# A fused decoder layer on eight cores: first rstd by Ln and Exp on ScalarE, zero fills as ScalarE copies, a limit that is constant, the last item in halves, squares on GpSimd, and a new order

## The chip, the cores and the metric

The kernel runs on the 8 cores of one Trainium2 chip. Every core does the same program on its own 4 of the 32 batch items, with no exchange between cores. The metric is the device time of the slowest core in microseconds (us), as the median of several runs. One core has TensorE (PE, with its weight loads PEld), VectorE (DVE), ScalarE (ACT), GpSimd (POOL) and SyncE (SP); each works through its own list of instructions in order, and semaphores hold an instruction until what it needs is there.

## The reference, cut to what matters

```python
x = x + attn(layernorm(x))        # x: 32 items of 128 tokens x 128
x = x + xattn(layernorm(x), ctx)  # queries from x, keys and values are ctx itself
x = x + ffn(layernorm(x))
# attn: a second layernorm with gamma, beta; 16 heads of 8; token q sees k with q-32 <= k <= q;
#       softmax, product with v, W_out, plus its own input
# xattn: 16 heads of 8, all 128 context tokens seen, softmax
def act_quant(x):                 # per token
    scale = 127.0 / clip(max(abs(x)), EPS)
    return clip(round(x * scale), -128, 127) / scale
# ffn: g, u = act_quant(x) @ wq_gate.T, act_quant(x) @ wq_up.T   (128 -> 512)
#      h = square(relu(g)) * u;   y = act_quant(h) @ wq_down.T   (512 -> 128)
# wq_*: weights rounded to -1, 0, 1 times their mean absolute value
```

## The kernel before

The order of all work is one text, `ORDER_TEXT` (line 47). Each word is a step, a part, an item and the PSUM banks (8 in all) that it fills: `s1.0.1@4567` is step s1, part 0, item 1, into banks 4 to 7. Every engine runs the words whose step it has, in the order of the text (`run`, L137 and after). A step into a bank waits (`is_free`) until the bank's last occupant has been read. So the text decides both the order on each engine and which readers hold a bank.

The steps of an item, by stage. **Self-attention:** sstats (mean and variance, DVE), spow (the first rstd, POOL: a multiply-add and a `pow`), z (normalise, DVE), zT (transpose, PE), xn (ACT), projections qp, k0 or kp, and v (PE, taken by ACT as qtake, ktake, vtake). k0 is the key projection of item 0 alone, whose masked copies for four heads sk1 makes on DVE straight from PSUM; the keys of items 1 to 3 go through kp, ktake and sk2 on POOL. s1 makes the scores of a band (first 16 matmuls that write the mask, then 16 for the products), smax their row maxima (DVE), snT, sntake and sneg add the negative maxima into the second, transposed scores s2; sexp (ACT, two halves), spv (products with v), stake, sOT, snorm, sOn, sonT, sP, x1 (the sum). sbase prepares what x1 adds, on POOL. **Cross-attention** has the same steps with c: xstats, xpow (POOL), xq, cT, cqtake, c1, cmax, cnT, cntake, cneg, c2, cexp, cpv, ctake, cOT, cnorm, x2 (POOL; for the last item lx2 on DVE). **Feed-forward:** fstats, fpow (rstd on POOL), centre, fmax, great (maximum times rstd, at least EPS), inv, fac, shift (ACT; for the last item lshift on DVE), xqT, xqtake, gate, up, relu and square (ACT), gated (times up, DVE), hmax, hgreat, hinv, hfac, hshift, hT, htake, dn, yscale (POOL), y, store. fprod is five small POOL instructions that make scales from great. warm is a matmul of zeros with no reader.

At the start DVE sets zeros and masks, POOL fills the borders of s_v and c_v (`surround`, L331 to L333), SP issues all loads in the order x item 0, w1, x items 1 to 3, w2, c_kT, c_kn, and ACT loads its function table with a scrap Exp (L451). wsum (DVE, 128x1536) waits for w2.

Lines that the text uses: L451 scrap Exp, L358 first rstd, L858 z, L567 seen (the mask, broadcast by PE), L693 warm, L579 mask and L592 products of s1, L718 v, L386 sk2, L392 ck1 (the keys of the cross stage, POOL), L619 c1, L498 the exponentials, L883 reciprocal in snorm and cnorm, L949 lshift, L529 relu, L534 square, L956 gated, L961 hmax, L968 hgreat, L984 hshift of the last item, L779 hT, L788 dn, L990 y, L817 the copy `copies`, L838 a 128x1 product of weight means.

Of the kernel before, what the change touches and what calls it, by code (L numbers as in the profile page):

```python
# [52 lines left out]
wcross.0.0@0 ck1.0.0 qtake.0.2 s1.0.1@4567 wmean.0.0 sexp.1.0 sk2.0.2 spv.0.0@1 smax.0.1 spv.1.0 sk2.0.3 smax.1.1
s1.0.2@2345 stake.0.0 wround.0.0 s1.0.3@6701 smax.0.2 wround.1.0 smax.1.2 sOT.0.0@2 wround.2.0 snT.0.1@3 snorm.0.0
sntake.0.1 snT.0.2@4 v.0.1@5 wround.3.0 sntake.0.2 v.0.2@3 smax.0.3 vtake.0.1 wround.4.0 sOn.0.0@2 smax.1.3 vtake.0.2
s2.0.1@4567 sonT.0.0 ck1.1.0 ck1.2.0 sneg.0.1 wround.5.0 s2.0.2@2301 sexp.0.1 wround.6.0 wround.7.0 sexp.1.1 spv.0.1@4
wround.8.0 sneg.0.2 snT.0.3@5 sbase.2.2 spv.1.1 sexp.0.2 sP.0.0@6 ck1.3.0 stake.0.1 x1.0.0 spv.0.2@2 xstats.0.0
sntake.0.3 sexp.1.2 sOT.0.1@3 xpow.0.0 s2.0.3@6745 snorm.0.1 xq.0.0 spv.1.2 sOn.0.1@3 stake.0.2 cT.0.0@0 sneg.0.3
cqtake.0.0 sonT.0.1 sOT.0.2@2 sexp.0.3 sP.0.1@3 snorm.0.2 x1.0.1 sOn.0.2@2 sexp.1.3 xstats.0.1 c1.0.0@0167 xpow.0.1
sonT.0.2 spv.0.3@4 cmax.0.0 spv.1.3 sP.0.2@5 stake.0.3 cmax.1.0 c2.0.0@2301 sOT.0.3@4 xq.0.1 cnT.0.0@6 x1.0.2 cT.0.1@7  # L60
cntake.0.0 snorm.0.3 cqtake.0.1 cneg.0.0 xstats.0.2 c1.0.1@6745 cexp.0.0 xpow.0.2 cexp.1.0 cmax.0.1 cpv.0.0@2
sOn.0.3@3 sonT.0.3 cpv.1.0 cmax.1.1 c2.0.1@0167 ctake.0.0 xq.0.2 cOT.0.0@4 sP.0.3@5 cnorm.0.0 cnT.0.1@2 cT.0.2@3
cntake.0.1 x1.0.3 x2.0.0 cqtake.0.2 cneg.0.1 xstats.0.3 c1.0.2@4523 fstats.0.0 cexp.0.1 xpow.0.3 centre.0.0 fpow.0.0
fmax.0.0 cexp.1.1 cmax.0.2 cpv.0.1@0 cpv.1.1 cmax.1.2 c2.0.2@6745 ctake.0.1 great.0.0 xq.0.3 cnT.0.2@2 fprod.0.0
cOT.0.1@3 cntake.0.2 inv.0.0 cT.0.3@0 fac.0.0 cneg.0.2 cnorm.0.1 cqtake.0.3 shift.0.0 cexp.0.2 x2.0.1 c1.0.3@0123
fstats.0.1 cexp.1.2 centre.0.1 fpow.0.1 cpv.0.2@6 cmax.0.3 xqT.0.0@7 xqtake.0.0 cpv.1.2 cmax.1.3 gate.0.0@7 ctake.0.2
c2.0.3@4501 relu.0.0 fmax.0.1 square.0.0 cnT.0.3@7 great.0.1 cOT.0.2@6 inv.0.1 fprod.0.1 cntake.0.3 fac.0.1 up.0.0@2
# [60 lines left out]
def build(nc, x, ctx_k, ctx_t, w_first, w_second, out):  # L128
    with ExitStack() as stack:
# [19 lines left out]
        def is_free(eng, step, g):  # L149

            for was, item, part in BEFORE[step, g]:
                if was == "kp":
                    eng.wait_ge(emptied["kp"], item)
# [880 lines left out]
```

## Time and profile before

| | before |
|---|---|
| median of 3 runs (lowest, highest) | 71.43 us (70.88, 71.49) |
| the profiled execution's own time | 70.36 us |
| its span, slowest core; all cores | 68.5 us; 68.0 to 68.5 us |
| PE, DVE, ACT, POOL busy | 81%, 67%, 57%, 52% of the span |

The span runs from the first to the last instruction of the slowest core (core 5). The chain that ended last is 38% PE, 23% DVE, 17% POOL and 10% ACT. A busy time is an average over three stages of different character: the start to about 14 us, the attention stages to about 50 us, where PE is nearly always busy, and the feed-forward tail, where DVE and ACT are.

### The profile page before, as it was taken

To read this page: it belongs to the slowest core of one execution; us is meant where nothing else is said; L and a number is where in the kernel's file an instruction comes from. 1 tells how busy PE (TensorE), PEld (TensorE's weight loads), DVE (VectorE), ACT (ScalarE), POOL (GpSimd) and SP (SyncE) were. 2 spreads that over 40 slices of the span, in tenths; PEclk is the share of its full clock that TensorE was granted. 3 is DMA by queue.
4 is the path that set the end of the run, shared out by engine and by line. 5 is a ranking of instruction groups with operands and counts; after the bars stand their busy time and mean duration, and the time that the engine had idled before them with its cause. 6 is when DMAs were issued, how large, how long until landed. Compare 5 with 4: busy or idle time off the path is not lost.

```text
span 68.5 us, 2594 instructions; the slowest of 8 cores (68.0 to 68.5 us)
## 1 busy us (share of the span) xinstructions
PE 55.3 (81%) x1052; PEld 34.3 (50%) x1052; DVE 46.2 (67%) x130; ACT 38.9 (57%) x76; POOL 35.9 (52%) x101
## 2 busy tenths in 40 slices
...
DMA packets 2091, 2.25 MB, mean 33 GB/s; under 512 B 160, under 2 KB 1824, under 8 KB 2080
## 3 DMA queue, kind: packets, MB, share of 16 engines
...
q14 instruction: 3, 0.02, 0.1%
HBM read 1.84 MB, written 0.26 MB: 31 GB/s over the span
## 4 chain that ended last, share of the span: by engine, by line
PE 38%; DVE 23%; POOL 17%; ACT 10%; issue 8%; DVEq 0%; POOLq 0%
PE psum L671 8%; DVE c_neg L872 5%; PE psum L609 5%; PE psum L628 3%; PE psum L619 3%; POOL s_rstd L368 3%; POOL s_rstd L358 3%; ACT hidden L534 3%; ACT hidden L542 2%; PE psum L779 2%; PE psum L684 2%; PE psum L592 2%; DVE hidden L956 2%; PE psum L788 2%; DVE s_neg L872 2%
## 5 line engine op out<-in xcount | busy, mean ns | idle before, releaser
L872 DVE TENSOR_REDUCE c_neg<-psum 128x8 bf16<-128x1024 f32 x8 | 9.4, 1218 | 1.9 <-PE psum L619 1.9
L498 ACT ACTIVATE s_exp<-psum 128x1024 f32<-128x1024 f32 x8 | 8.1, 1034 | 1.9 <-PE psum L648 1.9
L498 ACT ACTIVATE c_exp<-psum 128x1024 f32<-128x1024 f32 x8 | 7.7, 1017 | 0.7 <-PE psum L648 0.7
L872 DVE TENSOR_REDUCE s_neg<-psum 128x8 bf16<-128x512 f32 x8 | 5.1, 685 | 1.9 <-PE psum L592 1.9
L671 PE MATMUL psum<-c_exp,c_v 128*32 128x128 f32 x128 | 5.2, 278 | 0.7 <-ACT c_exp L498 0.5
L671 PEld LDWEIGHTS psum<-c_exp,c_v 128*32 128x32 f32 x128 | 3.1, 109 | 4.3 <-ACT c_exp L498 3.4
L348 POOL TENSOR_SCALAR c_var<-c_mv 128x1 f32<-128x1 f32 x4 | 0.8, 191 | 8.0 <-DVE c_mv L844 7.9
L619 PE MATMUL psum<-c_k,c_q 32*128 32x512 f32 x32 | 4.6, 637 | 0.3 <-DVE c_o L885 0.2
L671 PE MATMUL psum<-s_exp,s_v 128*32 128x128 f32 x128 | 4.7, 277 | 0.1
L628 PE MATMUL psum<-c_q,c_k 32*128 32x128 f32 x128 | 4.7, 283 | 0.0
L609 PE MATMUL psum<-s_q,s_k 32*128 32x128 f32 x128 | 4.7, 283 | 0.0
L693 PE MATMUL psum<-zeros 128*128 128x512 bf16 x13 | 4.7, 455 | 0.0
L779 PE MATMUL psum<-ident,hidden 128*128 128x128 f32 x16 | 2.9, 307 | 2.2 <-ACT hidden L542 2.2
L895 DVE TENSOR_TENSOR x<-psum,base 128x128 f32<-128x128 f32 x4 | 1.1, 284 | 5.1 <-PE psum L739 5.1
L609 PEld LDWEIGHTS psum<-s_q,s_k 32*128 32x128 f32 x128 | 3.9, 186 | 0.9 <-issue 0.9
L628 PEld LDWEIGHTS psum<-c_q,c_k 32*128 32x128 f32 x128 | 3.9, 186 | 0.8 <-DVE c_neg L872 0.8
L458 ACT ACTIVATE xnT<-psum,w 128x128 f32<-128x128 f32 (+1 forms) x3 | 1.5, 493 | 4.7 <-PE psum L701 4.7
L505 ACT COPY s_oT<-psum 128x256 f32<-128x256 f32 x4 | 1.5, 372 | 4.6 <-PE psum L671 4.6
L671 PEld LDWEIGHTS psum<-s_exp,s_v 128*32 128x32 f32 x128 | 3.2, 109 | 1.7 <-ACT s_exp L498 1.0
L592 PE MATMUL psum<-s_k,s_q 32*32 32x256 f32 x128 | 3.8, 445 | 0.3 <-POOL s_k L386 0.3
L779 PEld LDWEIGHTS psum<-ident,hidden 128*128 128x128 f32 x16 | 1.8, 150 | 3.4 <-issue 2.3
L436 POOL TENSOR_TENSOR x<-c_o,x 128x128 f32<-128x128 f32 x3 | 1.4, 453 | 3.7 <-DVE c_o L885 3.7
(141 smaller groups left out, 141.7 us busy)
## 6 DMA issues: line engine op xcount, KB each, us to landing
...
```

The costliest lines, as they stand in the source:

```text
L358: G.tensor_tensor(s_rstd[:, 0, items], s_var[:, 0, items], minus_half[:, 0:len(each_of(p))], ALU.pow)\
L368: G.tensor_tensor(s_rstd[:, 1, items], s_var[:, 1, items], minus_half[:, 0:len(each_of(p))], ALU.pow)\
L498: nc.scalar.activation(exp[:, g % EXPS, 2 * half:2 * half + 2, :], two_banks(scores, g, half), ACT.Exp, scale=SCALE).then_inc(emptied[scor ...
L534: nc.scalar.activation(hidden[:, g, :], hidden[:, g, :], ACT.Square).then_inc(h_squared, 1)
L592: last = mm(bank("s1", g, i)[by_head(c, BLOCK), 0:HPC * SEEN], s_q[rows, queries], s_k1[rows, g, :, first:first + SEEN], start=False, stop ...
L609: mm(bank("s2", g, i)[:, by_head(j, S)], s_k1[rows, g, j, :], s_q[rows, token(g)], start=False, stop=False, skip_group_check=True)
L619: last = mm(bank("c1", g, i), c_q[rows, g, :], c_k1[rows, :, token(g)], start=True, stop=True, skip_group_check=True)
L628: mm(bank("c2", g, i)[:, by_head(j, S)], c_k1[rows, j, token(g)], c_q[rows, g, :], start=(j == 0), stop=False, skip_group_check=True)
L671: last = mm(to[VC * two:VC * (two + 1), by_head(i, S)], v[:, g].rearrange("p h c -> p (h c)")[:, first:first + VC], exp[:, g % EXPS, 2 * i ...
L693: mm(bank("warm", i), zeros[:, 0:128], zeros[:], start=True, stop=True, skip_group_check=True)
L779: last = tr(bank("hT", g)[:, at], hidden[:, g, at], ident[:])
L872: V.tensor_reduce(neg[:, g, 2 * half:2 * half + 2, 0:HPC], two_banks(name, g, half)[:, :, 0:HPC * width] .rearrange("p i (j k) -> p i j k" ...
```

## The change

It does these things. The first rstd (spow) is Ln and then Exp on ScalarE in place of POOL; ACT loads one function table by hand that holds both. Two loads (w1 and c_kT) are issued by ACT in place of SP, ahead of the table. The zero borders of s_v and c_v are ACT copies from `zeros`; POOL keeps the ones. Item 1's keys go the way of item 0's (k0 and sk1, `EARLY` = 2). The mask of s1 takes 4 matmuls over all 128 rows and 4 over the first block in place of 16. In the quantiser of the feed-forward input the limit becomes a constant, so that inv, fac and shift no longer wait for rstd; great moves to POOL as a sixth instruction of fprod, hgreat as a second one of yscale. Squares of items 0 to 2 are POOL products of 128x512. The last item (3) has its negative maxima added in two halves (lnT, lntake, lneg), its mean from the accumulated sum of lx2, its relu, square and gating in halves, its hshift, transposes, htake and dn in halves. The order text is new, with 20 warm matmuls in place of 13: eight at the start, twelve in the tail.

The diff, cut to its core, indented less:

```diff
+EARLY = 2
...
-const.0.0 negs.0.0 const.1.0 slots.0.0 slots.1.0 fill.0.0 sstats.0.0 seen.0.0@0 warm.0.0@7 fill.1.0 seentake.0.0
...
+const.0.0 warm.0.0@7 negs.0.0 fill.0.0 warm.1.0@7 slots.0.0 sfill.0.0 warm.2.0@7 slots.1.0 const.1.0 warm.3.0@7
...
-sp.dma_start(w1[:], w_first).then_inc(w1_in, 16)
...
-sp.dma_start(c_kT[:], ctx_t).then_inc(kT_in, 16)
...
-def surround(v, signal):
-    G.memset(v[:].rearrange("p b h c -> p (b h) c")[:, :, VALUES:2 * VALUES], 0.0).then_inc(signal, 1)
-    G.memset(v[:, :, H, 0:VALUES], 0.0).then_inc(signal, 1)
-    G.memset(v[:, :, 0:H, HD:HD + 1], 1.0).then_inc(signal, 1)
...
+    G.memset(s_v[:, :, 0:H, HD:HD + 1], 1.0).then_inc(v_set, 1)
+    G.memset(c_v[:, :, 0:H, HD:HD + 1], 1.0).then_inc(c_set, 1)
+    G.memset(minus_round[:], -ROUND).then_inc(rounds_set, 1)
+    G.memset(plus_round[:], ROUND).then_inc(rounds_set, 1)
+    G.memset(ones[:], 1.0).then_inc(rounds_set, 1)
...
-def sstats(p, i):
-    items = items_of(p)
-    pool.wait_ge(s_stats, N_STATS * GROUPS[p][1])
-    G.tensor_scalar(s_var[:, 0, items], s_mv[:, items, 1], 1.0 + EPS, EPS * EPS, ALU.mult, ALU.add)\
...
+    pool.wait_ge(f_maxed, g + 1)
+    pool.wait_ge(f_powed, g + 1)
+    G.tensor_scalar(sm[:, 0:1], sm[:, 8:9], f_rstd[:, g, 0:1], EPS, ALU.mult, ALU.max).then_inc(f_great, 1)
...
-    G.tensor_scalar(sm[:, 7:8], sm[:, 6:7], 127.0, 0.0, ALU.mult, ALU.add).then_inc(f_scaled, 1)
+    G.tensor_scalar(sm[:, 7:8], sm[:, 6:7], 127.0, 1.0 / EPS, ALU.mult, ALU.mult).then_inc(f_scaled, 1)
...
+def square(g, i):
+    pool.wait_ge(emptied["gate"], g + 1)
+    G.tensor_tensor(hidden[:, g, :], hidden[:, g, :], hidden[:, g, :], ALU.mult).then_inc(h_squared, 1)
 def y_scale(g, i):
+    pool.wait_ge(h_maxed, g + 1)
+    G.tensor_scalar(h_small[:, g, 1:2], h_small[:, g, 0:1], f_small[:, g, 6:7], EPS, ALU.mult, ALU.max)\
+        .then_inc(h_great, 1)
     pool.wait_ge(h_great, g + 1)
...
-act.wait_ge(half_set, 1)
-nc.scalar.activation(table_scrap[:], minus_half[:, 0:1], ACT.Exp).then_inc(table_in, 1)
+act.dma_start(w1[:], w_first).then_inc(w1_in, 16)
+act.dma_start(c_kT[:], ctx_t).then_inc(kT_in, 16)
+nc.scalar.preload_act_table_set("natural_log_exp_and_others")
+def surround(v, signal):
+    def step(g, i):
+        if i == 0:
+            act.wait_ge(zeros_set, 1)
+            nc.scalar.copy(v[:].rearrange("p b h c -> p (b h) c")[:, :, VALUES:2 * VALUES],
+                           zeros[:, 0:1].unsqueeze(2).to_broadcast([128, B * (H + 1), VALUES])).then_inc(signal, 1)
+            nc.scalar.copy(v[:, :, H, 0:VALUES],
+                           zeros[:, 0:1].unsqueeze(2).to_broadcast([128, B, VALUES])).then_inc(signal, 1)
...
+def spow(p, i):
+    items = items_of(p)
+    if p == 0:
+        act.wait_ge(eps_set, 2)
+    act.wait_ge(s_stats, N_STATS * GROUPS[p][1])
+    nc.scalar.activation(s_var[:, 0, items], s_mv[:, items, 1], ACT.Ln, bias=eps_s[:, 0:1], scale=1.0 + EPS)\
+        .then_inc(s_powed, 1)
+    act.wait_ge(s_powed, 2 * p + 1)
+    nc.scalar.activation(s_rstd[:, 0, items], s_var[:, 0, items], ACT.Exp, scale=-0.5).then_inc(s_powed, 1)
...
+        act.wait_ge(filled[scores], g + 1 + (half if scores == "c2" and g == LAST else 0))
...
-def square(g, i):
-    act.wait_ge(emptied["gate"], g + 1)
-    nc.scalar.activation(hidden[:, g, :], hidden[:, g, :], ACT.Square).then_inc(h_squared, 1)
+def last_relu(g, half):
...
+def last_square(g, i):
+    act.wait_ge(emptied["gate"], LAST + 1)
+    nc.scalar.activation(hidden[:, LAST, FF // 2:FF], hidden[:, LAST, FF // 2:FF], ACT.Square)\
+        .then_inc(last_squared, 1)
...
-        for c in range(BLOCKS):
-            first = BAND if c else BAND + BLOCK
-            mm(bank("s1", g, i)[by_head(c, BLOCK), 0:HPC * SEEN], ident_4[rows, :],
-               seen[rows, first:first + SEEN].unsqueeze(1).to_broadcast([RG, HPC, SEEN]),
...
+        mm(bank("s1", g, i)[:, 0:HPC * SEEN], unit[rows, :],
+           seen[rows, BAND:BAND + SEEN].unsqueeze(1).to_broadcast([RG, HPC, SEEN]),
+           start=True, stop=False, skip_group_check=True)
...
+    for i in range(CH):
+        rows = row_group(i)
+        mm(bank("s1", g, i)[0:BLOCK, 0:HPC * SEEN], ident_4[rows, :],
+           seen[rows, BAND + BLOCK:BAND + BLOCK + SEEN].unsqueeze(1).to_broadcast([RG, HPC, SEEN]),
...
-    if g == 0:
-        pe.wait_ge(emptied["k0"], 1)
+    if g < EARLY:
+        pe.wait_ge(emptied["k0"], g + 1)
     else:
-        pe.wait_ge(s_k_alone, g)
+        pe.wait_ge(s_k_alone, g - EARLY + 1)
...
+def last_half_turned(half, i):
+    is_free(pe, "lnT", half)
+    pe.wait_ge(emptied["c1"], 2 * LAST + half + 1)
+    rows = slice(half * 2 * RG, (half + 1) * 2 * RG)
+    mm(bank("lnT", half)[rows, 0:S], c_neg[:, LAST, 2 * half:2 * half + 2].rearrange("p i r -> p (i r)"),
+       ident_b[:], start=True, stop=True, skip_group_check=True).then_inc(filled["lnT"], 1)
...
+def last_half_less(half, i):
+    pe.wait_ge(emptied["lnT"], half + 1)
+    for j in range(HPC):
+        for i in range(2 * half, 2 * half + 2):
...
+def last_half_h_turn(half, i):
+    is_free(pe, "lhT", half)
+    pe.wait_ge(last_h_shifted, half + 1)
+    for c in range(FC // 2):
+        at = slice(c * 128, (c + 1) * 128)
+        last = tr(bank("lhT", half)[:, at], hidden[:, LAST, (half * FC // 2 + c) * 128:(half * FC // 2 + c + 1) * 128],
+                  ident[:])
...
+def down(g, half):
+    if half == 0:
+        is_free(pe, "dn", g)
+    if g == LAST:
+        pe.wait_ge(emptied["lhT"], half + 1)
+        chunks = range(half * FC // 2, (half + 1) * FC // 2)
+    else:
...
-        V.tensor_copy(copies[:].rearrange("p (i r) -> p i r", r=BLOCK),
-                      ident[:, 0:BLOCK].unsqueeze(1).to_broadcast([128, CH, BLOCK])).then_inc(ident_b_set, 1)
+        dve.wait_ge(ident_b_set, 2)
+        V.tensor_copy(unit[:].rearrange("p (i r) -> p i r", r=BLOCK),
+                      ident_4[:].unsqueeze(1).to_broadcast([128, CH, BLOCK])).then_inc(ident_b_set, 1)
...
-    dve.wait_ge(filled["k0"], 1)
-    V.tensor_tensor(s_k1[:, 0], bank("k0", 0)[:, 0:S].unsqueeze(1).to_broadcast([128, HPC, S]),
+    dve.wait_ge(filled["k0"], g + 1)
...
-    V.tensor_tensor(x2[:, g, :], c_o[:, g, :], x1[:, g, :], ALU.add).then_inc(last_c_summed, 1)
+    V.scalar_tensor_tensor(out=x2[:, g, :], in0=c_o[:, g, :], scalar=1.0, in1=x1[:, g, :], op0=ALU.mult,
+                           op1=ALU.add, accum_out=f_small[:, g, 9:10]).then_inc(last_c_summed, 1)
...
+    if g == LAST:
+        dve.wait_ge(last_c_summed, 1)
+        V.scalar_tensor_tensor(out=xc[:, g, :], in0=f_small[:, g, 9:10].to_broadcast([128, D]), scalar=-1.0 / D,
+                               in1=x2[:, g, :], op0=ALU.mult, op1=ALU.add).then_inc(f_centred, 1)
+        return
...
-def great(g, i):
...
+def inverse(g, i):
     dve.wait_ge(f_maxed, g + 1)
-    V.tensor_scalar(f_small[:, g, 0:1], f_small[:, g, 8:9], f_rstd[:, g, 0:1], EPS, ALU.mult, ALU.max)\
...
-def inverse(g, i):
-    dve.wait_ge(f_great, g + 1)
-    V.reciprocal(f_small[:, g, 1:2], f_small[:, g, 0:1]).then_inc(f_inverse, 1)
+    V.reciprocal(f_small[:, g, 1:2], f_small[:, g, 8:9]).then_inc(f_inverse, 1)
...
     dve.wait_ge(f_inverse, g + 1)
-    V.tensor_scalar(f_small[:, g, 2:3], f_small[:, g, 1:2], f_rstd[:, g, 0:1], 127.0, ALU.mult, ALU.mult)\
+    V.tensor_scalar(f_small[:, g, 2:3], f_small[:, g, 1:2], 127.0, 127.0 * EPS ** -1.5, ALU.mult, ALU.min)\
...
+def last_gated(g, i):
+    if i == 0:
+        dve.wait_ge(last_relued, 1)
+        dve.wait_ge(filled["up"], LAST + 1)
+        V.tensor_tensor(last_once[:], hidden[:, LAST, 0:FF // 2], bank("up", LAST)[:, 0:FF // 2], ALU.mult)\
+            .then_inc(last_half_gated, 1)
+    elif i == 1:
+        dve.wait_ge(last_half_gated, 1)
+        V.tensor_tensor(hidden[:, LAST, 0:FF // 2], hidden[:, LAST, 0:FF // 2], last_once[:], ALU.mult)\
+            .then_inc(last_half_gated, 1)
+    else:
...
+        V.tensor_tensor(hidden[:, LAST, FF // 2:FF], hidden[:, LAST, FF // 2:FF],
+                        bank("up", LAST)[:, FF // 2:FF], ALU.mult).then_inc(emptied["up"], 1)
...
 def h_factored(g, i):
     dve.wait_ge(h_inverse, g + 1)
-    V.tensor_scalar(h_small[:, g, 3:4], h_small[:, g, 2:3], f_small[:, g, 7:8], None, ALU.mult)\
+    dve.wait_ge(f_scaled, N_FSCALED * (g + 1))
+    V.tensor_scalar(h_small[:, g, 3:4], h_small[:, g, 2:3], 127.0, f_small[:, g, 7:8], ALU.mult, ALU.min)\
         .then_inc(h_factor, 1)
...
-def h_shift(g, i):
-    if g != LAST:
-        return
-    dve.wait_ge(h_factor, g + 1)
...
+def last_half_h_shift(half, i):
+    dve.wait_ge(h_factor, LAST + 1)
+    at = slice(half * FF // 2, (half + 1) * FF // 2)
+    V.tensor_scalar(hidden[:, LAST, at], hidden[:, LAST, at], h_small[:, LAST, 3:4], ROUND, ALU.mult, ALU.add)\
```

What the new order does at three places, as the instructions stand in the lists of the engines. First ACT at the start of the program, up to xn of item 0 (L458 before, L479 after). Before:

```order
L451 ACT_TABLE_LOAD
L451 ACTIVATE table_scrap<-minus_half 128x1
L485 CAST seen<-psum 128x224
L458 ACTIVATE xnT<-psum,w 128x128
L464 COPY s_q<-psum 128x128
```

And after, on the same engine from its first instruction:

```order
L447 DMA w<-in_w_first 128x386
L448 DMA c_kT<-in_ctx_t 128x512
L450 ACT_TABLE_LOAD
L457 CAST s_v<-zeros 128x68x9
L459 CAST s_v<-zeros 128x4x9
L457 CAST c_v<-zeros 128x68x9
L459 CAST c_v<-zeros 128x4x9
L506 CAST seen<-psum 128x224
L469 ACTIVATE s_var<-s_mv,eps_s 128x1
L472 ACTIVATE s_rstd<-s_var 128x1
L479 ACTIVATE xnT<-psum,w 128x128
```

The first rstd (L469 and L472) now stands behind two DMA issues, the table load, four zero fills and the take of the mask; there is one table load in the whole list.

Second POOL in the feed-forward tail, after fstats of item 2. Before, from the rstd of item 2 (L348, L350) to that of item 3:

```order
L348 TENSOR_SCALAR f_var<-f_mv 128x1
L350 TENSOR_TENSOR f_rstd<-f_var,minus_half 128x1
L440 TENSOR_SCALAR h_small<-h_small,wc 128x1
L423 TENSOR_SCALAR f_small<-f_small 128x1
L425 TENSOR_TENSOR f_small<-f_small 128x1
L427 TENSOR_TENSOR f_small<-f_small 128x1
L430 TENSOR_SCALAR f_small<-f_small,wc 128x1
L432 TENSOR_SCALAR f_small<-f_small 128x1
L348 TENSOR_SCALAR f_var<-f_mv 128x1
```

And after, from fprod of item 2 (that of item 1 stands just ahead of it, in the same six rows):

```order
L412 TENSOR_SCALAR f_small<-f_small,f_rstd 128x1
L414 TENSOR_SCALAR f_small<-f_small 128x1
L416 TENSOR_TENSOR f_small<-f_small 128x1
L418 TENSOR_TENSOR f_small<-f_small 128x1
L421 TENSOR_SCALAR f_small<-f_small,wc 128x1
L423 TENSOR_SCALAR f_small<-f_small 128x1
L431 TENSOR_TENSOR hidden<-hidden 128x512 x2
L344 TENSOR_SCALAR f_var<-f_mv 128x1
```

The squares of items 1 and 2 (L431) stand back to back, behind both fprods and ahead of the rstd of item 3.

Third DVE in the tail, from lx2 of item 3 (L912 before, L990 after). Before:

```order
L912 TENSOR_TENSOR x<-c_o,x 128x128
L842 BN_STATS f_bn<-x 128x6
L844 BN_AGGR f_mv<-f_bn 128x2
L923 TENSOR_SCALAR xc<-x,f_mv 128x128
L956 TENSOR_TENSOR hidden<-hidden,psum 128x512
L927 TENSOR_REDUCE f_small<-xc 128x1
L934 TENSOR_SCALAR f_small<-f_small,f_rstd 128x1
L939 RECIPROCAL f_small<-f_small 128x1
L943 TENSOR_SCALAR f_small<-f_small,f_rstd 128x1
L949 TENSOR_SCALAR xr<-xc,f_small 128x128
```

And after:

```order
L990 SCALAR_TENSOR_TENSOR x,f_small<-c_o,x 128x128
L1003 SCALAR_TENSOR_TENSOR xc<-f_small,x 128x128
L1011 TENSOR_REDUCE f_small<-xc 128x1
L920 BN_STATS f_bn<-x 128x6
L922 BN_AGGR f_mv<-f_bn 128x2
L1016 RECIPROCAL f_small<-f_small 128x1
L1022 TENSOR_SCALAR f_small<-f_small 128x1
L1028 TENSOR_SCALAR xr<-xc,f_small 128x128
L1035 TENSOR_TENSOR hidden<-hidden,psum 128x512
L1057 TENSOR_REDUCE h_small<-hidden 128x1
```

The gating of item 1 (L956, now L1035) has moved from ahead of lshift (L949, now L1028) to behind it, and great (L934) has gone from the list.

## Rows read from the trace of the kernel before

**Rows 1.** The page's head and the busy time of PE.

```profile
span 68.5 us, 2594 instructions; the slowest of 8 cores (68.0 to 68.5 us)
PE 55.3 (81%) x1052; PEld 34.3 (50%) x1052; DVE 46.2 (67%) x130; ACT 38.9 (57%) x76; POOL 35.9 (52%) x101
```

**Rows 2.** Windows: stretch, length, busy us per engine, granted clock, DMA, GB/s.

```profile
20.00:24.00 4.00, 4.00 (x141) 3.06 (x144) 0.43 (x1) 2.42 (x4) 3.74 (x7) 1.00 0.02 6
...
60.00:62.00 2.00, 0.62 (x4) 0.16 (x3) 1.88 (x8) 1.89 (x4) 0.27 (x1) 1.00 0.00 0
...
64.00:66.00 2.00, 1.56 (x12) 1.09 (x10) 0.59 (x2) 0.84 (x2) 0.00 (x0) 0.50 0.22 66
```

**Rows 3.** Timeline of the start: start us, us, engine, line, what, idle before.

```profile
0.72 1.28 ACT L451 ACT_TABLE_LOAD   x1 [0.72 <-PEq L1026]
...
1.17 0.42 SPq L302 DMA_DIRECT2D w<-in_w_first  x1
...
2.02 0.20 ACT L451 ACTIVATE table_scrap<-minus_half 128x1 f32<-128x1 f32 x1
...
4.56 0.35 DVE L858 TENSOR_SCALAR z<-x_in,s_mv,s_rstd 128x128 f32<-128x128 f32 x1 [0.96 <-POOL s_rstd L358]
```

**Rows 4.** Timeline of PE, warm, s1, v and c1 of the items.

```profile
3.42 0.36 PE L567 MATMUL psum<-seen,copies 32*128 32x224 bf16 x1 [3.42 <-DVE copies L817]
...
7.97 1.40 PE L592 MATMUL psum<-s_k,s_q 32*32 32x256 f32 x32
...
14.04 0.33 PE L579 MATMUL psum<-seen,ident 32*32 32x256 bf16 x16 [0.20 <-ACT s_k L469]
14.66 0.73 PE L592 MATMUL psum<-s_k,s_q 32*32 32x256 f32 x32 [0.29 <-POOL s_k L386]
...
18.99 0.91 PE L718 MATMUL psum<-w,xnT 128*128 128x128 f32 x6
...
30.57 1.14 PE L619 MATMUL psum<-c_k,c_q 32*128 32x512 f32 x8
...
45.72 1.14 PE L619 MATMUL psum<-c_k,c_q 32*128 32x512 f32 x8 [0.24 <-DVE c_o L885]
```

**Rows 5.** Timeline of DVE and POOL where the two overlap.

```profile
2.26 1.10 DVE L817 CAST copies<-ident 128x128 bf16<-128x128 f32 x1
...
3.18 0.10 POOL L342 MEMSET plus_round<- 128x1 f32 x1
...
13.48 1.04 POOL L386 TENSOR_TENSOR s_k<-s_k,of_slot 128x512 f32<-128x512 f32 x1
...
14.50 0.69 POOL L392 TENSOR_SCALAR c_k<-c_kT,of_slot 128x512 f32<-128x512 f32 x1
...
14.57 0.62 DVE L838 TENSOR_TENSOR wc<-wc,wmean 128x1 f32<-128x1 f32 x1
```

**Rows 6.** Timeline of the tail of the last item.

```profile
50.86 1.92 ACT L498 ACTIVATE c_exp<-psum 128x1024 f32<-128x1024 f32 x2
...
54.51 0.26 DVE L883 RECIPROCAL c_rs<-psum 128x16 f32<-128x16 f32 x1
...
57.90 0.29 DVE L949 TENSOR_SCALAR xr<-xc,f_small 128x128 f32<-128x128 f32 x1
...
61.72 0.68 DVE L961 TENSOR_REDUCE h_small<-hidden 128x1 f32<-128x512 f32 x1
...
63.67 0.98 PE L779 MATMUL psum<-ident,hidden 128*128 128x128 f32 x4
...
66.21 0.35 DVE L990 SCALAR_TENSOR_TENSOR y_out<-psum,h_small,x 128x128 f32<-128x128 f32 x1 [0.68 <-PE psum L788]
```

**Rows 7.** Groups of instructions: line, operation, shape, count, busy us, mean ns.

```profile
L529 ACT ACTIVATE hidden<-psum 128x512 f32<-128x512 f32 x4 | 2.4, 597 | 1.1 <-PE psum L760 1.1
L956 DVE TENSOR_TENSOR hidden<-hidden,psum 128x512 f32<-128x512 f32 x4 | 2.7, 679 | 0.1
L464 ACT COPY s_q<-psum 128x128 f32<-128x128 f32 x2 | 0.5, 270 | 1.3 <-PE psum L710 1.3
```

More of the change, by code:

```diff
@@ L53 @@
[L53 to L67, printed above, removed]
@@ L68 @@
-cnorm.0.2 shift.0.1 cneg.0.3 gated.0.0 xqT.0.1@7 cexp.0.3 warm.4.0@6 x2.0.2 warm.5.0@6 hmax.0.0 cexp.1.3 cpv.0.3@6
-fstats.0.2 centre.0.2 fpow.0.2 xqtake.0.1 fmax.0.2 cpv.1.3 hgreat.0.0 hinv.0.0 yscale.0.0 gate.0.1@7 great.0.2
-ctake.0.3 up.0.1@0 inv.0.2 fprod.0.2 relu.0.1 fac.0.2 cOT.0.3@1 hfac.0.0 warm.6.0@6 hshift.0.0 cnorm.0.3 warm.7.0@6
-lx2.0.3 square.0.1 fstats.0.3 hT.0.0@1 shift.0.2 centre.0.3 fpow.0.3 htake.0.0 gated.0.1 xqT.0.2@7 xqtake.0.2 fmax.0.3
-dn.0.0@1 great.0.3 gate.0.2@0 inv.0.3 fprod.0.3 up.0.2@7 fac.0.3 relu.0.2 lshift.0.3 hmax.0.1 xqT.0.3@6 square.0.2
```

151 lines of the change are left out of this document (89 added, 62 removed).

## The prediction

> **What bounds the kernel now.** I read the page's head first: PE is busy 55.3 of 68.5 us, but that is a mean over stages [rows 1]. The windows split it. From 20 to 24 us PE is busy for all 4.00 us; from 60 to 62 it is busy 0.62 of 2 us, and DVE (1.88) and ACT (1.89) are full; from 64 to 66 the granted clock is 0.50, the 1.2 GHz level, after a stretch in which PE had little to do [rows 2]. So there are three stages: a start that waits for the first normalisation, attention stages that PE bounds, and a tail that is one chain through DVE and ACT. I then read the timelines of PE, ACT, DVE and POOL side by side and followed the new order by hand over the old durations. The hinge is c1 of item 3, at 45.72 [rows 4]: what comes earlier shifts it, and what comes later is measured from it. I call it H.
>
> The profiled execution took 70.36 us with a span of 68.5; 1.86 us lie around the span, and the change does not touch them. The median is 71.43, 1.07 above that execution. I work out what the span loses and take it from the median.
>
> **The start.** Before, z of item 0 begins at 4.56, after 0.96 us of waiting for POOL's `pow` [rows 3]. Ln and Exp are 128x1 instructions like the scrap Exp (0.20 us), so the operation itself gets cheaper. But ACT is late. From 0.72 it issues two loads, each about 0.42 by SP's row, to about 1.6; it loads the table for 1.28, to 2.9 [rows 3]; then come four fills. A take of 512 elements is 597 ns and one of 128 is 270 ns [rows 7], 0.85 ns an element; a fill of 612 is then 0.68, one of 36 about 0.19, and with 0.1 of overlap at each the four end at 4.25. The take of the mask adds 0.25, Ln 0.3 and Exp with its wait 0.25: z begins at 5.1, 0.55 later than before. Bounds: if ACT's issues cost nothing z begins at 4.25; if issues and fills cost double, at 7.3. I take the middle, because SP's row is the same kind of instruction. Of the 0.55, 0.2 comes back behind z, where matmuls run faster (next), so the products of s1 of item 0 begin at 8.3, not 7.97.
>
> The clock at the start: the granted column says 1.00, but the same 32 products take 1.40 at 7.97 and 0.73 at 14.66 [rows 4], a factor of two, the 1.2 and the 2.4 GHz level. Before, PE's first work is at 3.42 (it waits for `copies`) and it is still slow at 7.97 [rows 4]. After, warm matmuls start when `zeros` is set, at about 1.15, some 2.3 us earlier. I take 0.73 for the products at 8.3: they end at 9.05 against 9.37. If the rise comes no earlier, that 0.67 is lost.
>
> The setup of the masks costs nothing: `copies` took 1.10 beside POOL's memsets [rows 5], but z now waits for ACT until 5.1, so the new copy, with anything up to 1.10, is covered by over 1 us.
>
> **To item 1's scores and to H.** Before, s1 of item 1 opens at 14.04 and its products wait for sk2 on POOL until 14.66 [rows 4]. After, these keys come from sk1 on DVE, behind wsum; by wsum's place they are there by about 13, ahead of need. But v of all items, 0.91 at 18.99 [rows 4], now partly stands ahead of this point, and the lead of 0.3 and a wait of 0.2 go to it: products at about 14.5, 0.15 earlier, with 0.9 of work already done. sk2 of item 2 stands behind three ck1 (0.69 each), yet item 1's sk2 (1.04) [rows 5] and two fills have left POOL; it is ready about 2 us before s1 of item 2 needs it. The new mask is 8 matmuls for 16 that take 0.33 [rows 4]; the saving is between 0 and half, 0.17; I take 0.1, 0.3 for three items. sOn of item 2 (0.3) moves behind c1 of item 0. So c1 of item 0 comes 0.15 + 0.9 + 0.3 + 0.3 = 1.65 earlier than 30.57. From there to H are three cycles of (45.72 - 30.57) / 3 = 5.05 [rows 4], of c1, cmax, cnT, cntake and cneg, which the order keeps; in the first, xq of item 1 now parts the two halves of cmax. I take 0.05 for it, as PE has sOn there: **H is 1.6 earlier**. Bounds: z at 7.3 leaves 0; z at 4.25 and the full saving on the masks give 2.2.
>
> **From H to the end.** Before: cnorm of item 3 at H + 8.79, lshift ends at H + 12.47, hmax begins at H + 16.0, y ends at H + 20.84 [rows 6]. Four pieces.
>
> To cnorm: cexp of item 3 began at H + 5.14 [rows 6]. Its maxima in halves bring 0.15, but relu of item 0 (0.60) [rows 7] now stands ahead of it on ACT; shifts of items 1 and 2 stand ahead of ctake. And squares: a POOL product of 128x512 is 1.04 by sk2 [rows 5], against relu's like on ACT. While it runs DVE can be shut out: L838, a 128x1 product, took 0.62 and ended at 15.19, exactly when POOL's L392 did (14.50 + 0.69); `copies` took 1.10 and ended at 3.36, 0.08 after POOL's last memset [rows 5]. The square of item 0 meets the centring of item 2 and delays DVE by 0.4. Together cnorm is at H + 9.4: 0.6 lost.
>
> cnorm to the end of lshift, 3.68: gated of item 1 (0.68) [rows 7] and great (0.2) leave, the mean from the sum replaces one wait for bn, and lshift meets the rest of the square of item 1, 0.15. That is 2.95: 0.73 won.
>
> To hmax, 3.53: gated of item 1 comes back here (0.68), two hgreat leave (0.3), the last gating is three pieces of 256 in place of one of 0.68, each between 0.34 and 0.68, taken as 0.36 since the 128-wide lshift is 0.29 [rows 6], so 0.4 more; gated of item 2 waits 0.2 for its square. That is 4.5: 0.97 lost.
>
> hmax to y, 4.84: hgreat goes (0.25), only half of hshift comes before the transposes (0.2), half of four transposes is 0.36 with warm matmuls holding the clock, against 0.98 [rows 6], and htake and dn overlap by halves (0.3). That is 3.5: 1.34 won. hfac needs the new limit from fprod of item 3; POOL ends it about 2 us earlier, which covers it.
>
> Sum: -0.6 + 0.73 - 0.97 + 1.34 = 0.5. With 1.6 that is 2.1: **71.43 - 2.1 = 69.3 us**.
>
> **A rule that speaks against the change.** That rows 5 show holds for one 128x1 product and one copy; no row has a 128x128 lshift or centring beside a POOL product. The Trainium skill, page SBUF — State Buffer, section Who interferes with whom, says that a DVE instruction that uses two ports (copies and tensor_scalar from SBUF to SBUF) or reads two SBUF operands shares a port pair with GpSimd, and that whoever starts first keeps it for the whole instruction. By that rule (the two rows agree) centring and lshift are held as I counted; the rows read narrowly would leave out 0.75 us, the first rival.
>
> **The rivals.**
> Ports never collide in the tail: 0.4 + 0.15 + 0.2 come back, 68.5 us. For it: most of DVE's work here reads PSUM, as gated does, or reduces. Against it: both rows of overlap [rows 5].
>
> The start takes the gain back: ACT's issues and fills are dear, z begins at about 7, H does not move, and only the tail's 0.5 is left: 70.9 us. For it: eight instructions now stand ahead of the first rstd on one engine. Against it: SP's row.
>
> Slower: DVE does not get in between POOL's instructions. `copies` waited past a whole run of memsets [rows 5]. Then lx2 and the centring of item 3, with two SBUF inputs, would wait from H + 10.0 through fprod of item 2 and both squares to H + 13.2, 3.2 us, less the 0.35 already counted: 72.2 us. It decides from a wait of 2.1 on. Against it: L838 got in when L392 ended, and fprod leaves gaps between dependent instructions.
>
> That the change does not do what it says can only be in the clock: if the warm matmuls do not hold it, 0.5 of the tail is lost, within the range.
>
> **How the numbers follow.** My forecast 0.52 (its own range 68.3 to 70.4: lshift behind both squares is 1.0 more, a dearer start the rest); no collision 0.25; the start 0.14; slower 0.09. The predicted time is the first, 69.3. The range reaches into the second and the third: 67.5 (no collision, with H 2.2 earlier and something over) to 71.0; about 0.08 is left out below and 0.1 above. A measurement of this kernel tells about 1%, 0.7 us, from no change. Faster than 70.7: 0.50 of the first, all 0.25, 0.03 of the third, 0.78. Within 1%: 0.14. Slower: 0.08.
>
> **What would show it.** z of item 0 near 5.1, behind ACT's fills; the products of s1 of item 0 in 0.73; no wait of s1 of item 1 for POOL; c1 of item 3 near 44.1; cnorm of item 3 later from c1 than 8.79; DVE instructions of 0.3 us that last to the end of a POOL square; hmax to y in 3.5 us; a granted clock of 1.00 to the end. I am wrong if z begins past 6, if H moves by under 0.6 or over 2.5, or if a long wait of DVE stands beside a square.

## The result, and the profile after

The changed kernel takes **74.54 us** (median of 4 runs, 74.20 to 74.81) against 71.18 of the one before in the same series: a ratio of 1.047, 95% interval 1.040 to 1.054. It is slower by 3.4 us where I had forecast 69.3, and lies outside my range.

The profiled execution took 74.81 us. The page's head and the busy time of PE, which answer to [rows 1], and two lines of the list of spans and clocks by core:

```profile
span 73.0 us, 2559 instructions; the slowest of 8 cores (69.2 to 73.0 us)
PE 60.3 (83%) x1028; PEld 36.7 (50%) x1028; DVE 47.5 (65%) x129; ACT 40.1 (55%) x84; POOL 37.1 (51%) x101
...
core 4: 69.2 us, clock 0.992
core 5: 73.0 us, clock 1.000
```

The first thing to see is the spread: cores that do the same work differ by 3.8 us, where before they lay within 0.5 [rows 1]. PE is busy 5 us longer with 24 matmuls fewer. The chain that ended last (start, length, what; some of its first pieces) begins with a load:

```profile
1.16 7.49 DMA x_in<-in_x
8.68 0.30 DVE s_bn L928
...
10.04 0.70 DVE s_k L942
...
11.52 1.09 PE psum L635 x32
...
13.10 2.02 PE psum L652 x32
```

x of items 1 to 3 lands at 8.65 us on this core; DVE's statistics wait for it, and the masked keys of item 0 (L942) stand behind them in DVE's list. The page's table of loads (KB, us from issue to landing), first before, then after:

```profile
c_kT<-in_ctx_t SPq DMA_DIRECT2D x1, 256.0 KB, 7.6
...
x_in<-in_x SPq DMA_DIRECT2D x1, 192.0 KB, 4.1
```

```profile
c_kT<-in_ctx_t ACTq DMA_DIRECT2D x1, 256.0 KB, 7.3
...
x_in<-in_x SPq DMA_DIRECT2D x1, 192.0 KB, 7.5
```

c_kT, issued last but one before, now moves beside x from the start. On the eight cores x of items 1 to 3 took 4.0 to 4.9 us before and 4.3 to 7.5 after. The Trainium skill, page DMA: Bandwidth & Descriptors, section Queues, rings and completion order, says that each DMA engine goes round-robin between the queues that have work for it; the trace agrees with it on cores 0, 2, 5 and 6 (6.7 to 7.5 us), while on the other four x took 4.3 to 5.0 beside the same transfer. In each pair of neighbours (0 and 1, 2 and 3, 4 and 5, 6 and 7) one core has x early and the other late. So it is in the profiles of all four kernels here with c_kT on ACT (4.3 to 5.8 us and 6.5 to 7.5), and which of the two is late changes from one to the next. Neighbours seem to share something that these loads compete for; what it is, no run here shows. Since the metric is the slowest core, the late one counts.

PE on this core (timeline: start, length), and on core 4, where x landed by 5.78, in the second fence:

```profile
11.16 1.45 PE L635 MATMUL psum<-s_k,s_q 32*32 32x256 f32 x32
...
13.03 2.09 PE L652 MATMUL psum<-s_q,s_k 32*128 32x128 f32 x32
...
19.45 0.89 PE L635 MATMUL psum<-s_k,s_q 32*32 32x256 f32 x32
```

```profile
8.96 1.34 PE L635 MATMUL psum<-s_k,s_q 32*32 32x256 f32 x32
...
10.62 1.18 PE L652 MATMUL psum<-s_q,s_k 32*128 32x128 f32 x32
```

The late load opened a pause of PE from 8.4 to 10.2 on core 5, and s2 of item 0 then took 2.09, where it took 1.17 on this core before and takes 1.18 on core 4. By its length PE ran at the 1.2 GHz level, which the granted column of core 5 (1.00) does not show. On core 0, where s2 took 2.09 too, the column does show it (two stretches, granted clock third from the end; then s2):

```profile
8.00:10.00 2.00, 0.51 (x5) 0.23 (x5) 1.96 (x9) 1.27 (x6) 1.26 (x5) 0.50 0.68 237
12.00:14.00 2.00, 2.00 (x47) 1.79 (x32) 2.00 (x3) 0.00 (x0) 1.90 (x5) 0.50 0.03 8
...
12.21 2.09 PE L652 MATMUL psum<-s_q,s_k 32*128 32x128 f32 x32
```

On cores 3 and 7, whose x came early (4.3 and 5.0 us), s2 took 1.86 and 1.70, so the late load is not all that leaves PE at the low level. Against core 4, core 5 is 2.2 us late at the products of item 0 (11.16 and 8.96) and 3.8 at those of item 1 (19.45 and 15.63).

### The profile page after: what moved, and what is told of

It reads as the page before. It is cut to its first block, busy times and chain, and to the rows that moved or that the text cites. A ratio compares the mean times of both kernels' runs of the same rounds, so it can differ in the third digit from the quotient of the medians.

```text
span 73.0 us, 2559 instructions; the slowest of 8 cores (69.2 to 73.0 us)
## 1 busy us (share of the span) xinstructions
PE 60.3 (83%) x1028; PEld 36.7 (50%) x1028; DVE 47.5 (65%) x129; ACT 40.1 (55%) x84; POOL 37.1 (51%) x101
## 4 chain that ended last, share of the span: by engine, by line
PE 51%; DVE 12%; POOL 11%; DMA 10%; issue 8%; ACT 3%; SPq 1%; POOLq 0%; DVEq 0%; ACTq 0%
DMA x_in<-in_x 10%; PE psum L652 7%; PE psum L731 7%; PE psum L671 6%; PE psum L662 5%; POOL hidden L431 4%; PE psum L635 4%; DVE c_neg L950 3%; PE psum L744 3%; PE psum L770 3%; PE psum L646 2%; PE psum L708 2%; PE psum L799 2%; POOL f_rstd L346 2%; PE psum L616 1%
## 5 line engine op out<-in xcount | busy, mean ns | idle before, releaser
L753 PE MATMUL psum<-zeros 128*128 128x512 bf16 x20 | 7.2, 478 | 1.2 <-DVE zeros L879 1.2
L652 PE MATMUL psum<-s_q,s_k 32*128 32x128 f32 x128 | 5.6, 321 | 0.0
L652 PEld LDWEIGHTS psum<-s_q,s_k 32*128 32x128 f32 x128 | 4.7, 220 | 1.1 <-issue 1.1
L479 ACT ACTIVATE xnT<-psum,w 128x128 f32<-128x128 f32 (+1 forms) x3 | 1.5, 494 | 5.7 <-PE psum L761 5.7
L761 PE MATMUL psum<-ident,z 128*128 128x128 f32 x4 | 1.6, 454 | 2.7 <-DVE z L936 2.7
L973 DVE TENSOR_TENSOR x<-psum,base 128x128 f32<-128x128 f32 x4 | 1.2, 292 | 4.1 <-PE psum L799 3.9
L770 PE MATMUL psum<-xnT,w 128*128 128x128 f32 (+1 forms) x12 | 3.6, 436 | 0.2 <-ACT xnT L479 0.2
L928 DVE BATCH_NORM_STATS2 s_bn<-x_in 128x6 f32<-128x128 f32 x4 | 1.0, 281 | 4.1 <-DMA x_in<-in_x 4.1
L753 PEld LDWEIGHTS psum<-zeros 128*128 128x128 bf16 x20 | 2.1, 112 | 3.1 <-DVE zeros L879 1.2
```

Source lines behind the costliest of these rows:

```text
L652: mm(bank("s2", g, i)[:, by_head(j, S)], s_k1[rows, g, j, :], s_q[rows, token(g)], start=False, stop=False, skip_group_check=True)
L753: mm(bank("warm", i), zeros[:, 0:128], zeros[:], start=True, stop=True, skip_group_check=True)
L761: last = tr(bank("zT", p)[:, t * S:(t + 1) * S], z[:, g, :], ident[:])
L770: mm(bank(step, p)[:, 0:len(each_of(p)) * S], weights, xnT[:, tokens_of(p)], start=True, stop=True, skip_group_check=True).then_inc(filled ...
```

## The experiments

Medians of a run of the kernel before in the same series were 70.95 to 71.22.

**1. c_kT given back to SP, w1 left on ACT.**

```diff
-act.dma_start(c_kT[:], ctx_t).then_inc(kT_in, 16)
+sp.dma_start(c_kT[:], ctx_t).then_inc(kT_in, 16)     # SP: behind w2
```

> The changed kernel with c_kT alone given back to SP, behind w2; w1 stays on ACT. Theory 1a: what delays x items 1 to 3 is c_kT, 256 KB that came behind w2 before and now come ahead of x; w1 stood ahead of x items 1 to 3 before too. Then they land by 6 us on every core and the time is about 70.9 us. Theory 1b: any load on a second queue delays them, w1 with its 193 KB too: landing at 7 to 8 us on the slowest core, 73 us or more.

71.54 us (1.005 of before, 1.000 to 1.010): 3.0 us back from one line, 0.6 above the 70.9 of theory 1a. On the eight cores x took 3.2 to 4.2. From its page:

```profile
x_in<-in_x SPq DMA_DIRECT2D x1, 192.0 KB, 3.8
```

**2. Both loads given back to SP, in their old places.**

> The changed kernel with w1 and c_kT issued by SP again, in the places of the queue that they had before. Theory 1 (the loads): a second queue beside SP's took bandwidth from the load of x items 1 to 3, which landed up to 3 us late on the slowest cores. Then the first statistics of items 1 to 3 start at about 5.8 us on every core, the spans of the eight cores lie within 1 us of each other, and the time is 74.5 less about 3.8 (the 73.0 of the slowest core against the 69.2 of the fastest): about 70.7 us. Since ACT is free 0.9 us earlier, z may begin near 4.4. Theory 2 (the new order and ACT's list are slow by themselves, wherever the loads are issued): about 74.5 us, spans still 69 to 73.

73.2 us (1.032, 1.027 to 1.036). A miss of mine: z came at 4.31 as said, but x took 5.7 us in the slowest core, for w1 again stood ahead of it in the queue, and statistics of items 1 to 3 began at 5.8 to 7.4. (The kernel before has the same queue, with x in 4.0 to 4.9; why it took longer here is open.) That much lateness the list of before bore (5.7 to 6.6 there, and keys at 7.04 all the same, since only the statistics of item 1 stood ahead of them); the new list, with those of all three ahead, turns each part of it into a delay: statistics at 5.81 and products of item 0 at 8.18 on core 0, at 7.39 and 9.87 on core 4. w1 on ACT is thus, in the new order, a part of the change that pays.

**3. The kernel before, with the two loads on ACT alone.**

> The kernel before with one edit of the change alone: w1 and c_kT issued by ACT ahead of its table. Theory 1 (the loads): statistics of item 1 start at up to 8.7 us in place of 5.8 on some cores, spans of the cores spread over 3 us, and the time is 71.2 + 2.5 to 3 = about 73.9 us. Theory 2 (the loads are harmless by themselves): 71.2 us, within 1%.

73.34 us (1.031, 1.025 to 1.037): the move of both loads by itself costs 2.4 us. Statistics of item 1 began at 6.2 to 8.4.

**4. The work of item 0 ahead of the rest in the lists of DVE, ACT and PE**, with the loads as in the change.

> The changed kernel with its loads as they are, but the work of item 0 up to its scores ahead of the statistics, rstd, xn and transposes of items 1 to 3 in the lists of DVE, ACT and PE. Theory 1 in its form 'late data behind a list in order': the products of s1 of item 0 start at about 8.0 on the slowest core too, in place of 11.2; items 1 to 3 are still late, so of the 3 us about 1 comes back: 73.5 us. If the place in the lists is the whole of it: about 71 us. If the late data alone sets the end, with no part for the place in the lists: 74.5 us.

No gain: its four runs took 74.77, 76.08, 76.14 and 76.17 us. The products of item 0 did start at 8.3 to 8.8 on every core, as expected, but s2 of item 0 then waited for xn of item 1 (they share a bank), and on six cores it took 2.09, with PE at the low level again. This order is no cure, but it does not settle what the place in the lists is worth. Behind the keys of item 0 the statistics of items 1 to 3 now begin at 8.3 to 8.5 on every core, even where x came early, and the slowest core (5) is one of those. Its load of x, and DVE:

```profile
x_in<-in_x SPq DMA_DIRECT2D x1, 192.0 KB, 4.7
...
8.33 0.28 DVE L928 BATCH_NORM_STATS2 s_bn<-x_in 128x6 f32<-128x128 f32 x1
```

**5. Four warm matmuls in the pause**, with the late load.

```diff
-... sbase.1.1 sk1.0.0 zT.0.1@3 ...
+... sbase.1.1 sk1.0.0 warm.20.0@7 warm.21.0@7 warm.22.0@7 warm.23.0@7 zT.0.1@3 ...
```

> The changed kernel with four more warm matmuls on PE ahead of the transposes of item 1, where PE of the slowest core had nothing from 8.4 to 10.2 us. Nothing else moves, and x items 1 to 3 still land late. Theory 'clock': part of the loss is that PE, left idle by the late load, stays at the low level, so that s2 of item 0 takes 2.09 us on the late cores and 1.17 on the others, and s1 of item 1 comes 2 us later than the 1.4 to 2.2 us of lateness alone would give. Then s2 takes 1.17 on every core, s1 of item 1 starts near 17.5 on the slowest core in place of 19.45, and the time is about 72.8 us. Rival 'late data alone': s2 of item 0 keeps 2.09 or the time stays at 74.5.

72.96 us (1.018, 1.009 to 1.027): 1.6 us back, as theory 'clock' said, with x as late as before (statistics at 8.71 on the slowest core). s2 of item 0 took 1.17 on all eight cores. PE of the slowest core:

```profile
8.24 1.91 PE L753 MATMUL psum<-zeros 128*128 128x512 bf16 x4
...
11.19 1.18 PE L635 MATMUL psum<-s_k,s_q 32*32 32x256 f32 x32
...
12.70 1.17 PE L652 MATMUL psum<-s_q,s_k 32*128 32x128 f32 x32
```

Cores with x early gain too: c1 of item 0 comes at 29.9 on three of them (1, 5 and 7), where the changed kernel has 30.7 to 31.4 on its four. So the 1.6 is not only clock that the late load cost. That the 3.0 us of c_kT are about half lateness and half clock is an estimate from these runs and from the 2.2 of 3.8 above, and not shown.

**6. The mask in 16 matmuls again**, on top of 1 (the loop of before in place of the two loops of four).

> The changed kernel with c_kT given back to SP (71.5 us) and the mask of s1 in 16 matmuls on 32x32 pieces, as before the change. Theory 'the 8 matmuls are slower': mask and products of an item take 1.15 us in the changed kernel and 0.94 in the one before, since 32x32 pieces run side by side and 128-wide ones do not; three items give back 0.6: 70.9 us. Rival (my own step before the run): 8 matmuls are cheaper than 16 by 0.1 an item, so it becomes 0.3 slower: 71.8 us.

70.42 us (0.989, 0.985 to 0.993): 1.1 us back, and faster than the kernel before. Mask and products of item 1 on core 4, changed kernel, then this one:

```profile
15.37 0.29 PE L616 MATMUL psum<-seen,unit 32*128 32x256 bf16 x4
15.59 0.29 PE L622 MATMUL psum<-seen,ident 32*32 32x256 bf16 x4
15.63 0.89 PE L635 MATMUL psum<-s_k,s_q 32*32 32x256 f32 x32
```

```profile
15.16 0.33 PE L618 MATMUL psum<-seen,ident 32*32 32x256 bf16 x16
15.29 0.91 PE L631 MATMUL psum<-s_k,s_q 32*32 32x256 f32 x32
```

The products begin 0.26 after the first of 8 matmuls and 0.13 after the first of 16. A single one of these takes 0.28, so sixteen of 32x32 run side by side (0.33 together), but four that span all 128 rows of the output do so too (0.29 together); in this my expectation was wrong. The price is that the new mask comes in two groups of different shape, and the second begins 0.22 after the first (15.59 - 15.37). Why it waits is not shown. Counted to c1 of item 0 on two cores whose x came alike (29.98 and 29.20), the 16 are worth 0.8; four items of 0.13 are 0.5 of it, and the rest was not located.

**7. Squares of items 0 to 2 on ACT**, on top of 1.

```diff
-G.tensor_tensor(hidden[:, g, :], hidden[:, g, :], hidden[:, g, :], ALU.mult).then_inc(h_squared, 1)
+nc.scalar.activation(hidden[:, g, :], hidden[:, g, :], ACT.Square).then_inc(h_squared, 1)
```

> The changed kernel with c_kT given back to SP (71.5 us) and the squares of items 0 to 2 given back to ACT, behind the relu of their items. Theory 'shared port': lshift took 1.16 us beside the POOL square and 0.29 before; it takes 0.29 again, centre of item 2 0.29 in place of 0.94, and the tail is shorter by 0.8: about 70.7 us. Rival: ACT is full in the tail, so that three squares of 0.62 there cost what the port gives back: 71.5 us; or the squares on POOL were off the path: no change.

71.93 us (1.009, 1.005 to 1.014), no gain over 1. In the changed kernel lshift and the square ran like this (DVE, then POOL, core 5), and lshift without the square, in this experiment, in the third fence (core 4, from c_rs of item 3):

```profile
59.78 0.25 DVE L961 RECIPROCAL c_rs<-psum 128x16 f32<-128x16 f32 x1
...
62.02 1.16 DVE L1028 TENSOR_SCALAR xr<-xc,f_small 128x128 f32<-128x128 f32 x1
...
67.31 0.69 DVE L1057 TENSOR_REDUCE h_small<-hidden 128x1 f32<-128x512 f32 x1
...
70.71 0.35 DVE L1079 SCALAR_TENSOR_TENSOR y_out<-psum,h_small,x 128x128 f32<-128x128 f32 x1 [0.42 <-PE psum L861]
```

```profile
62.05 2.03 POOL L431 TENSOR_TENSOR hidden<-hidden 128x512 f32<-128x512 f32 x2
```

```profile
56.17 0.25 DVE L961 RECIPROCAL c_rs<-psum 128x16 f32<-128x16 f32 x1
...
58.41 0.29 DVE L1028 TENSOR_SCALAR xr<-xc,f_small 128x128 f32<-128x128 f32 x1
...
63.41 0.69 DVE L1057 TENSOR_REDUCE h_small<-hidden 128x1 f32<-128x512 f32 x1
```

The collision is real: lshift lasts until 63.18, 0.1 after the end of the first square (62.05 plus half of 2.03), and 0.87 longer than alone. By the rows it began 0.03 ahead of the square, so who starts first does not tell here who is held. But ACT takes it back: the square of item 0 now stands ahead of ctake there, and c_rs of item 3 comes at H + 9.88 (56.17 - 46.29) in place of H + 9.34.

**8. Squares of items 1 and 2 alone on ACT**, on top of 6.

> The changed kernel with c_kT on SP and the mask in 16 matmuls (70.4 us), and the squares of items 1 and 2 on ACT; that of item 0 stays on POOL. With all three on ACT lshift took 0.29 in place of 1.16, but normalisation of item 3 came at 9.87 us after c1 of item 3 and not 9.33, since the square of item 0 stood ahead of its exponentials on ACT. Theory: without that one, normalisation stays at 9.33, lshift takes 0.29, and 0.3 of the 0.87 is left at the end: 70.1 us. Rival: ACT takes it all back in the tail (two squares of 0.62 ahead of the takes of items 0 and 3): 70.4 us or more.

70.35 us (0.990, 0.986 to 0.995), which the times cannot tell from 6. The trace can: y ends at H + 20.31 on core 4, where it did at H + 20.62 on the changed kernel, so the 0.3 is there. (What I wrote of the exponentials is wrong: it was ctake that the square of item 0 held up.)

**9. No warm matmuls in the tail**, on top of 6.

> The changed kernel with c_kT on SP and the mask in 16 matmuls (70.4 us), without the twelve warm matmuls of the tail. Theory of the prediction: they hold the clock; without them the last transposes and dn run at the low level, 0.63 to 0.98 for four transposes and 0.38 to 0.6 for dn, and the time is 70.9 us. Rival: the kernel before had only seven in the tail and most of its cores kept the clock: no change, 70.4 us.

71.47 us (1.005, 1.000 to 1.009), 1.05 more than 6, twice what I expected. The traces show 0.6 of it: y ends at H + 21.2 on six of the eight cores (21.05 and 21.56 on the others), where it did at H + 20.62. The rest was not located. Windows of the tail on the slowest core of each (stretch, length, busy time of PE, PEld, DVE, ACT, POOL, granted clock, DMA share, GB/s), without and with the warm matmuls:

```profile
60.00:66.00 6.00, 4.20 (x21) 3.08 (x20) 4.89 (x16) 4.53 (x9) 4.20 (x15) 0.50 0.01 4
```

```profile
60.00:66.00 6.00, 4.65 (x33) 2.57 (x30) 5.20 (x18) 4.79 (x9) 4.39 (x15) 1.00 0.04 11
```

**10. Four parts undone**: c_kT, squares, mask, and xq of item 1 behind both maxima of item 0.

> The changed kernel with four parts undone: c_kT on SP, squares on ACT, mask in 16 matmuls, and xq of item 1 behind both halves of cmax of item 0. If the parts add: 71.5 - 0.8 (squares) - 0.6 (masks) - 0.2 to 0.6 (xq; between c1 of item 0 and its maxima 1.68 us passed in place of 1.28) = 69.5 to 69.9 us, faster than the kernel before (70.95). If the start of the new order is the bound whatever follows: 71 us or more.

70.56 us (0.989, 0.984 to 0.994): the parts do not add, for the squares give nothing (7). xq gave 0.12 between c1 of items 0 and 1 (5.68 against 5.80).

**11. Three more warm matmuls at the start**, on top of 6, and **12. the same with 8 and xq**.

```diff
-... warm.6.0@7 z.0.0 sbase.1.0 sbase.2.0 zT.0.0@0 warm.7.0@7 sstats.0.1 ...
+... warm.6.0@7 warm.20.0@7 z.0.0 sbase.1.0 sbase.2.0 zT.0.0@0 warm.7.0@7 warm.21.0@7 sstats.0.1 ...
-... zT.0.1@3 ...
+... warm.22.0@7 zT.0.1@3 ...
```

> The changed kernel with c_kT on SP and the mask in 16 matmuls (70.4 us), and three more warm matmuls on PE at the start: one ahead of the first transpose, one between it and the projections of item 0, one ahead of the transposes of item 1. Theory 'clock': PE's three pauses of 0.2 to 0.5 us there are what keeps it at the low level until s2 of item 0; in the one core that reached the high level by 5.2 us, the products of s1 of item 0 took 0.79 and the span was 66.8, 1.0 to 1.7 less than on the other cores. With the pauses filled all cores do so: products in 0.79 to 0.85, c1 of item 0 near 28.5, spans of 67 us, time 69.2 us. Rival: the level rises at a moment that these matmuls don't move: products in 1.4 on most cores, 70.4 us or a little more for the three matmuls.

> m_warm3 and m_sq12 together, with xq of item 1 behind both halves of the maxima of item 0. If the parts add: 70.4 - 1.2 - 0.3 - 0.1 = 68.8 us, 3% less than the kernel before. If the clock at the start does not follow the three matmuls: 70.0 us.

In the traces theory 'clock' holds on all cores: products of item 0 in 0.79 to 0.85 (1.05 to 1.40 on seven of the eight cores of 6), and in 11 c1 of item 0 at 28.4 to 29.0 and spans of 66.9 to 67.5 us. The time of 11 is 70.38 us (0.988, 0.982 to 0.993), no less than 6. In five of its six runs the slowest core took 67.9 to 68.9, and in three 2.6 to 2.7 us lie around the span, where all kernels without these three matmuls had 1.7 to 1.9; why is open. The time of 12 is **69.69 us** (0.979, 0.973 to 0.984), the best of all and 2% under the kernel before, but 0.9 above the 68.8 that I expected; 2.3 to 2.6 us lie around its span. Its slowest core:

```profile
span 67.3 us, 2629 instructions; the slowest of 8 cores (66.4 to 67.3 us)
...
5.24 0.45 PE L761 MATMUL psum<-ident,z 128*128 128x128 f32 x1
...
6.34 0.69 PE L770 MATMUL psum<-xnT,w 128*128 128x128 f32 x4
...
8.94 1.17 PE L652 MATMUL psum<-s_q,s_k 32*128 32x128 f32 x32
```

## Why the prediction was wrong, step by step

| | forecast | core 5 after |
|---|---|---|
| z of item 0 | 5.1 | 5.23 |
| products of s1 of item 0, their length | 8.3, 0.73 | 11.16, 1.45 |
| products of s1 of item 1 | 14.5 | 19.45 |
| H, c1 of item 3 | 44.1 | 50.44 |
| c_rs of item 3 | H + 9.4 | H + 9.34 |
| lshift ends | H + 12.3 | H + 12.74 |
| hmax of item 3 | H + 16.8 | H + 16.87 |
| y ends | H + 20.3 | H + 20.62 |

**The step that failed is "The start": the two loads were priced as ACT's issue time alone.** That price was right (z at 5.1, 5.23 measured). What was not asked is which transfer the moved one now runs beside, and what waits for that. c_kT beside x of items 1 to 3 costs 3.0 us (experiment 1), and both moves together 2.4 in the kernel before (3); the rival "the start takes the gain back" had the right place and the wrong cause, late instructions of ACT. Of the other rivals, "no collision" is out: beside a square the centring of item 2 took 0.94 and lshift 1.16, 0.29 each alone. "Slower" named the right direction with a mechanism that did not come: lx2 and the centring of item 3 took 0.29 each.

**The clock at the start.** The eight early warm matmuls were to bring 0.73 for the products; on the changed kernel they took 1.34 to 1.45 on all cores. Not how early PE starts mattered but that it paused. On core 0 it had reached the high level (the warm matmul at 5.97 took 0.38, on core 5 0.63) and fell again by 8 us, in the window above. Three matmuls in the pauses gave 0.79 to 0.85 (11).

**The new mask** was counted as a gain of 0.3 for three items. It is a loss of about 0.8 for four (6). I counted matmuls; what counts is how many groups of them go one after another.

**From c1 of item 0 to H** I kept the cycles of before plus 0.05: 15.2. It was 15.95 (34.49 to 50.44). The first cycle is 0.87 longer; xq explains 0.12 of it, and 0.4 is the unexplained wait at the end of this document. Most of the rest is a wait that I had not seen, for I took it that the order keeps these cycles: c1 of item 1 now uses bank 7, which x1 of item 2 (L973) must empty first. Before, c1 of item 1 did not wait for x1. After:

```profile
40.29 1.14 PE L662 MATMUL psum<-c_k,c_q 32*128 32x512 f32 x8 [0.32 <-DVE x L973]
```

**The tail** was right in its shape, four of four places within 0.45, but in part by luck. Its pieces were 0.55 lost, 0.28 won, 0.60 lost and 1.09 won, in place of 0.6, 0.73, 0.97 and 1.34: the sum was 0.22 won (20.84 - 20.62) in place of 0.5. The terms given for the first piece make 0.85 (0.60 + 0.4 - 0.15), not the 0.6 that was taken. The first and last of these came (cexp of item 3 at H + 5.62 on core 4, for 5.14), while the delay of DVE, 0.65 at the centring of item 2, did not reach c_rs. Mis-sized was lshift beside the square, 0.87 late in place of 0.15: it is held until the square ends, for the whole instruction, as the rule says that I had weighed (the Trainium skill, page SBUF — State Buffer, section Who interferes with whom); the trace agrees with it, but for who starts first (7). The clock in the tail (0.5 if the warm matmuls did not hold it) was worth 1.05 by the times and 0.6 by the traces (9).

The 0.22 is itself clock. Core 5 of the kernel before ran its end at the low level [rows 2]; its cores 0, 1, 2 and 6 kept the high one and ended at H + 20.33. H, the end of y and the window of the end on core 0 before:

```profile
45.77 1.14 PE L619 MATMUL psum<-c_k,c_q 32*128 32x512 f32 x8 [0.25 <-DVE c_o L885]
...
65.75 0.35 DVE L990 SCALAR_TENSOR_TENSOR y_out<-psum,h_small,x 128x128 f32<-128x128 f32 x1 [0.56 <-PE psum L788]
...
64.00:66.00 2.00, 1.12 (x12) 0.63 (x10) 0.90 (x3) 0.89 (x2) 0.00 (x0) 1.00 0.22 66
```

So at the same clock the new tail is 0.3 longer than the old one (20.62), and with the squares of items 1 and 2 on ACT as long (20.33 in 12). The moved work of the tail won nothing.

**Did the rest of the reasoning hold?** With the load, the mask and the pauses mended (12), H is at 44.1 to 45.1 on the eight cores, where I had forecast 44.1. That it fits is in part luck: c1 of item 0 came at about 28.4 on six cores, 0.5 ahead of the 28.9 of my sum, and the cycles behind it took 15.86 where I had 15.2. The gain that I saw ahead of H from earlier keys and moved work is there; three prices hid it.
